# Splitting the first batch's norm and gate between GpSimd and VectorE, and the first maxima in two bank pairs

## What was changed

The first batch's norm and gate, 46 parts now, are put on two engines by a table: parts whose operands are all in SBUF and that are no reductions go to GpSimd between its `low_parts`, statistics, reductions, reciprocals and one shift of bits stay on VectorE. Compound operations are split, since GpSimd gets only plain ones: a comparison is a subtraction and a comparison with zero there, and `scalar_tensor_tensor` becomes two operations, for the second batch on VectorE too. Each part waits for all earlier parts of both engines. The `rank` job moves from step 6 to step 15 of pair 14.

```diff
-FRONT_VECTOR = {(9, 0): ("statistics", 0), ..., (15, 2): ("owners", 1)}
+FRONT_WORK = (("vector", 9, 0, "statistics", 0), ("vector", 9, 1, "statistics", 1), ("vector", 9, 2, "statistics", 2),
+              ("vector", 9, 6, "spread", 0), ("vector", 9, 10, "spread", 1),
+              ("pool", 9, 14, "widen", 0), ("vector", 9, 14, "halve", 0),
+              ("pool", 10, 1, "root", 0), ("pool", 10, 1, "root", 1), ("pool", 10, 2, "root", 2), ("pool", 10, 3, "root", 3),
+              ("pool", 10, 4, "apply", 0), ... ("pool", 10, 7, "apply", 3),
+              ("pool", 10, 8, "rows", 0), ("pool", 10, 10, "rows", 1), ("pool", 10, 12, "rows", 2), ("pool", 10, 14, "rows", 3),
+              ("pool", 13, 4, "multiply", 0), ("vector", 13, 6, "top", 0), ("pool", 13, 10, "subtract", 0),
+              ("vector", 13, 10, "sums", 0), ("vector", 13, 11, "invert", 0), ("pool", 13, 12, "values", 0),
+              ("vector", 13, 14, "sums", 1), ("pool", 14, 2, "ratio", 0), ("vector", 14, 1, "best", 0),
+              ("pool", 14, 5, "margin", 0), ("pool", 14, 5, "match", 0), ("vector", 14, 5, "first", 0),
+              ...
+              ("pool", 15, 14, "where", 1), ("pool", 15, 14, "passed", 0),
+              ("vector", 15, 13, "owner", 0), ("pool", 15, 15, "owner", 1))
...
-        f.then(dve, nc.vector.tensor_tensor(square, root, root, ALU.mult))
-        f.then(dve, nc.vector.scalar_tensor_tensor(out=square, in0=square, scalar=-0.5, in1=variance, ...))
-        f.then(dve, nc.vector.scalar_tensor_tensor(out=root, in0=square, scalar=1.5, in1=root, ...))
+    then(unit.tensor_tensor(square, root, root, ALU.mult))
+    then(unit.tensor_tensor(square, square, variance, ALU.mult))
+    then(unit.tensor_scalar(square, square, -0.5, 1.5, ALU.mult, ALU.add))
+    return unit.tensor_tensor(root, root, square, ALU.mult)
...
+    def compared(out, left, right, op):
+        if name == "vector":
+            return unit.tensor_tensor(out, left, right, op)
+        then(unit.tensor_tensor(out, left, right, ALU.subtract))
+        return unit.tensor_scalar(out, out, 0.0, None, op)
+
+    f.wait_before(engine, b, f.number(kind, k))
...
+            for pp in range(PAIRS):
+                for s in range(PCH):
+                    low_parts(PCH * pp + s)
+                    ...
+                    front_at(nc, pool, "pool", f, pp, s)
```

```diff
+        early_mps = [mps[:], pair_bank[:].rearrange("p n c -> p (n c)")]
+        p1_banks = [sps[:, k // 2, k % 2 * 512:(k % 2 + 1) * 512] for k in range(4)]
+        hi1, lo1 = ph[:, 0:2, :], ph[:, 2:4, :]
...
+                if early and item >= 2:
+                    pe.wait_ge(s_mx, item - 1)
+                if not early:
                     pe.wait_ge(s_mx, item)
+                out = early_mps[item % 2] if early else mps[:]
...
+            for k in range(4):
+                project(1, k, p1_banks[k]).then_inc(s_misc, 1)
...
-            for t in range(PRO_V + 2):
-                if t < PRO_V:
-                    early_values(t)
-                if P1_TILE <= t < P1_TILE + 4:
-                    pe.wait_ge(s_used, 4 + t - P1_TILE)
-                    project(1, t - P1_TILE, misc[:]).then_inc(s_misc, 1)
...
+            early_values(0)
+            early_values(1)
+            pe.wait_ge(s_used, 4)
+            for t in range(LEAD_M):
+                if t == TB + 1:
+                    pe.wait_ge(s_used, PRO_MISC)
+                maxima(t)
+                if t == TB:
+                    pe.wait_ge(s_ident, 1)
+                    turn_maxima(0, PRO_MISC - 1, TB)
+                early_values(t + 2)
```

More of the change, by code:

```diff
@@ L38 @@
 PRO_MISC = 9
-P1_TILE = 8
 PRO_V = T
+assert LEAD_M + 2 == PRO_V
 JOBS = {0: ("values", 0), 1: ("maxima", 1), 2: ("project", 0), 4: ("project", 1), 6: ("project", 2), 8: ("project", 3),
         10: ("maxima", 0), 11: ("turn", 0), 12: ("add", 0), 13: ("turn", 1), 14: ("add", 1), 15: ("values", 1)}
[L46 to L56, removed]
@@ L57 @@
-FRONT_SCALAR = {(13, 8): "products", (14, 2): "logits"}
+FRONT_JOBS = {(10, 15): ("turnx", 0), (11, 15): ("turnx", 1), (12, 15): ("mix", 0), (14, 15): ("rank", 0)}
+FRONT_WORK = (("vector", 9, 0, "statistics", 0), ("vector", 9, 1, "statistics", 1), ("vector", 9, 2, "statistics", 2),
+              ("vector", 9, 6, "spread", 0), ("vector", 9, 10, "spread", 1),
+              ("pool", 9, 14, "widen", 0), ("vector", 9, 14, "halve", 0),
+              ("pool", 10, 1, "root", 0), ("pool", 10, 1, "root", 1), ("pool", 10, 2, "root", 2), ("pool", 10, 3, "root", 3),
+              ("pool", 10, 4, "apply", 0), ("pool", 10, 5, "apply", 1), ("pool", 10, 6, "apply", 2), ("pool", 10, 7, "apply", 3),
+              ("pool", 10, 8, "rows", 0), ("pool", 10, 10, "rows", 1), ("pool", 10, 12, "rows", 2), ("pool", 10, 14, "rows", 3),
[3 more added lines that the diff above has]
+              ("pool", 14, 5, "margin", 0), ("pool", 14, 5, "match", 0), ("vector", 14, 5, "first", 0),
+              ("pool", 14, 9, "match", 1), ("vector", 14, 8, "second", 0), ("pool", 14, 12, "match", 2),
+              ("vector", 14, 11, "first", 1), ("pool", 14, 15, "match", 3), ("pool", 14, 15, "count", 0),
+              ("pool", 15, 0, "share", 0), ("vector", 15, 1, "total", 0), ("pool", 15, 4, "share", 1),
+              ("vector", 15, 4, "weight", 0), ("pool", 15, 5, "over", 0), ("vector", 15, 5, "tally", 0),
+              ("pool", 15, 8, "summed", 0), ("vector", 15, 7, "tally", 1), ("pool", 15, 11, "place", 0),
+              ("vector", 15, 10, "where", 0), ("pool", 15, 14, "where", 1), ("pool", 15, 14, "passed", 0),
+              ("vector", 15, 13, "owner", 0), ("pool", 15, 15, "owner", 1))
@@ L85, in first_job, with front_job, spreads @@
     return PRO_MISC + sum(len(jobs_of(i)) for i in range(pp))
+def front_job(kind, k):
+    for (pair, slot), job in FRONT_JOBS.items():
+        if job == (kind, k):
+            return first_job(pair) + jobs_of(pair)[slot][2]
 def projected(pp):
     return first_job(pp) + 1 + max(number for kind, _, number in jobs_of(pp).values() if kind == "project")
+def spreads(a, pairs):
+    return 96 * pairs - (64 if a == 0 else 0)
 def value_tile(j):
@@ L143, in __init__, with then, number, parts_before @@
         self.rows = [sb("rows0", [P, 2, TB, ROW], F32)]
[L144 to L153, removed]
+        self.s_wg, self.s_w1, self.s_const, self.s_gexp = sem("s_wg"), sem("s_w1"), sem("s_const"), sem("s_gexp")
+        self.s_chain = {"vector": sem("s_vector_chain"), "pool": sem("s_pool_chain")}
+        self.s_part = [{"vector": sem("s_vector_part"), "pool": sem("s_pool_part")}, {"vector": sem("s_late_part")}]
+        self.steps = {"vector": 0, "pool": 0}
+    def then(self, engine, name, ins):
+        self.steps[name] += 1
+        ins.then_inc(self.s_chain[name], 1)
+        engine.wait_ge(self.s_chain[name], self.steps[name])
+    def number(self, kind, k):
+        return [work[3:] for work in FRONT_WORK].index((kind, k))
+    def parts_before(self, b, name, number):
+        return sum(b == 1 or work[0] == name for work in FRONT_WORK[:number])
+    def wait_before(self, engine, b, number):
+        for name, done in self.s_part[b].items():
+            before = self.parts_before(b, name, number)
+            if before:
+                engine.wait_ge(done, before)
+    def wait_part(self, engine, b, kind, k):
+        number = self.number(kind, k)
+        name = FRONT_WORK[number][0] if b == 0 else "vector"
+        engine.wait_ge(self.s_part[b][name], self.parts_before(b, name, number + 1))
 FRONT_CONSTANTS = 9
@@ L196, with root_of @@
 REFINED = 3
-def root_of(nc, dve, f, tiles, step):
+def root_of(nc, unit, then, f, tiles, step):
     variance, root, square = f.mv[:, tiles, 1], f.rstd[:, tiles], f.square[:, tiles]
     if step == 0:
[L203 to L208, removed]
-        f.then(dve, nc.vector.tensor_tensor(square, root, root, ALU.mult))
[L210 to L213, removed]
@@ L216, in shift_of @@
[L216 to L222, removed]
+        return unit.tensor_scalar(root.bitcast(I32), square.bitcast(I32), -1.0, float(HALF_ONE), ALU.mult, ALU.add)
+    then(unit.tensor_tensor(square, root, root, ALU.mult))
+    then(unit.tensor_tensor(square, square, variance, ALU.mult))
@@ new lines, in root_of, with halve_of, shift_of @@
+    then(unit.tensor_scalar(square, square, -0.5, 1.5, ALU.mult, ALU.add))
+    return unit.tensor_tensor(root, root, square, ALU.mult)
+def halve_of(nc, f, tiles):
+    return nc.vector.tensor_scalar(f.square[:, tiles].bitcast(I32), f.mv[:].bitcast(I32)[:, tiles, 1], 1, None,
+                                   ALU.logical_shift_right)
+def shift_of(nc, unit, then, f, tiles):
+    then(unit.tensor_tensor(f.shift[:, tiles], f.mv[:, tiles, 0], f.rstd[:, tiles], ALU.mult))
+    return unit.tensor_scalar(f.shift[:, tiles], f.shift[:, tiles], -1.0, None, ALU.mult)
@@ L224, in statistics_of, with spread_of, front_part @@
+def statistics_of(nc, f, tiles):
     for t in tiles:
```

(212 more changed lines are left out.)

122 lines of the change are left out of this document (65 added, 57 removed).

## The computation

```python
x = layernorm(x + (softmax(q @ k.T / 8) @ v) @ Wo + bo)          # first norm
q, k, v = split(x @ wqkv.T, 3)                                  # 8 columns each
attn = softmax(q[..., :, None] * k[..., None, :], axis=-1)      # 8 x 8 for each token
logits = einsum('bsej,bsj->bse', attn, v)
top_logits, idx = top_k(logits, 2)                              # the gate
scores = softmax(top_logits)
# each token is sent to its 2 experts: silu(a) * g @ w2[e].T, weighed by scores, summed
x = layernorm(x + combined)
```

## Where the time went without the edit

| what | value |
|---|---|
| median of 3 runs | 889.66 us (889.03 to 890.5) |
| the profiled execution | 888.91 us, span 887.2 us |
| busy, share of span | PE 87%, DVE 67%, ACT 76%, POOL 74% |
| `low_parts`, POOL L764, 128x1024 | 256 of 2137 ns, 543.1 us |
| maxima, DVE L814, 128x1024 | 256 of 1221 ns, 312.6 us |
| the two exponentials, ACT L670 and L671 | 256 each, 1121 and 1116 ns |

### Its profile

How to read it: one execution, slowest core, us unless ns; L and a number is a source line. 1 busy time by engine, 2 the same in 40 slices (tenths; PEclk the granted TensorE clock), 3 DMA queues, 4 the chain that set the end, 5 groups by cost and what they waited for, 6 DMA issues and landing times. The chain is left out here.

```text
span 887.2 us, 22214 instructions
## 1 busy us (share of the span) xinstructions
PE 772.4 (87%) x9180; PEld 527.8 (59%) x9180; DVE 591.6 (67%) x971; ACT 675.2 (76%) x832; POOL 658.6 (74%) x376
## 2 busy tenths in 40 slices
PE   1669999999999999999988799999978872699990
PEld 0225566666665656666655466666645662699990
DVE  4556666666666666666778877667787528655773
ACT  2659998989899998999986689998957872244451
POOL 2869987878788888888876669887957886674440
PEclk9999999999999999999998999999989995699995
DMA  4330319213030303022140121230300013321212
GB/s 169 71 75 2 75 30 176 53 35 73 5 73 5 76 2 75 16 63 48 29 106 4 37 73 37 73 78 31 76 1 2 5 38 90 91 80 50 80 37 83
DMA packets 43138, 49.30 MB, mean 56 GB/s; under 512 B 6785, under 2 KB 27655, under 8 KB 42912
## 3 DMA queue, kind: packets, MB, share of 16 engines
q1 hardware_dynamic: 40032, 43.58, 20.5%
q0 software_dynamic: 2496, 4.24, 1.4%
q10 hardware_dynamic: 512, 0.07, 0.0%
HBM read 14.28 MB, written 9.25 MB: 27 GB/s over the span
## 5 line engine op out<-in xcount | busy, mean ns | idle before, releaser
L764 POOL TENSOR_TENSOR pl<-p,ph 128x1024 f16<-128x1024 f32 x256 | 543.1, 2137 | 120.3 <-ACT ph L671 120.0
L814 DVE TENSOR_REDUCE mx<-mps 128x1 f32<-128x1024 f32 x256 | 312.6, 1221 | 130.0 <-PE mps L513 128.0
L670 ACT ACTIVATE p<-sps,escale 128x1024 f32<-128x1024 f32 x256 | 287.1, 1121 | 81.4 <-PE sps L499 68.7
L671 ACT ACTIVATE ph<-sps,escale 128x1024 f16<-128x1024 f32 x256 | 285.7, 1116 | 0.0
L586 PE MATMUL ops<-v,ph 128*128 128x65 f16 x2048 | 216.6, 194 | 6.4 <-DVE ao L849 6.3
L588 PE MATMUL ops<-v,ph 128*128 128x64 f16 x2048 | 216.3, 195 | 0.0
L590 PE MATMUL ops<-v,pl 128*128 128x65 f16 x2048 | 215.8, 193 | 0.0
L586 PEld LDWEIGHTS ops<-v,ph 128*128 128x128 f16 x2048 | 192.1, 97 | 39.8 <-issue 7.2
L588 PEld LDWEIGHTS ops<-v,ph 128*128 128x128 f16 x2048 | 191.3, 98 | 30.1 <-issue 1.1
L498 PE MATMUL sps<-q_hh,k_hl 128*128 128x512 f16 x512 | 197.6, 386 | 4.0 <-ACT ph L671 3.7
L499 PE MATMUL sps<-q_lm,k_h 65*128 65x512 f16 x512 | 197.8, 386 | 0.0
(11 more groups left out here) (192 smaller groups left out, 964.0 us busy)
## 6 DMA issues: line engine op xcount, KB each, us to landing
q_hh<-hi SPq DMA_DIRECT2D x64, 128.0 KB, 2.4
q_lm<-lo SPq DMA_DIRECT2D x32, 128.0 KB, 2.4
k_hl<-hi SPq DMA_DIRECT2D x32, 128.0 KB, 2.4
k_hl<-lo SPq DMA_DIRECT2D x32, 128.0 KB, 2.4
k_h<-hi SPq DMA_DIRECT2D x32, 128.0 KB, 2.5
sorted<-pad SPq DMA_DIRECT2D x1, 2990.0 KB, 19.9
xb<-sorted SPq DMA_DIRECT2D x46, 65.0 KB, 2.0
v<-in_w1T SPq DMA_DIRECT2D x8, 352.0 KB, 3.4
```

The source lines that it names most:

```text
L670: nc.scalar.activation(p32[:, n % 4, :], sps[:, n % 2, :], ACT.Exp, bias=EXP_BIAS, scale=escale[:, 0:1])
L671: nc.scalar.activation(ph[:, n % 4, :], sps[:, n % 2, :], ACT.Exp, bias=EXP_BIAS, scale=escale[:, 0:1]).then_inc(s_exp, 1)
L764: nc.gpsimd.tensor_tensor(pl[:, n % 4, :], p32[:, n % 4, :], ph[:, n % 4, :], ALU.subtract).then_inc(s_subp, 1)
L814: nc.vector.tensor_reduce(mx[:, i // TB, i % TB:i % TB + 1], mps[:], AX.X, ALU.max).then_inc(s_mx, 1)
```

## Timing with the edit

Change in run time: -2.8%.

The changed kernel takes 865.82 us, median of 9 runs (860.21 to 866.78); the kernel before, on the same chips, 890.36 us, median of 10 (888.1 to 893.24). The ratio is 0.9722, with a 95% interval of 0.9702 to 0.9741: 24.5 us less. In the profiled executions the span falls from 887.2 to 864.7 us, 22.5 us.

A forecast was written before the change was run, and what follows sets the result against it. Bounds: one shared bank pair in the prologue, TensorE in mid-loop with VectorE's tiny operations stretched, GpSimd at the loop's end. 11 + 8 + 3 - 1.5 = 20.5 us gained, so 869 us, 8 times in 10 between 859 and 880.

The forecast's parts named there:

- Prologue: Before the loop: with two bank pairs VectorE alone paces the fourteen first maxima, first GpSimd subtraction near 53; 11 us gained.
- Norm: First batch's norm in the loop: 11.6 us lost and about 3 behind it; half comes back, 8 us gained.
- Gate: First batch's gate, late in the loop: about 10 us lost to VectorE's chains, 8 go back; net 3 with pair 13.
- Second batch: On VectorE: square root, shift and places split into more operations, all on the closing chain; 1.5 us lost.
- The strongest way to a slower kernel: Some 50 small GpSimd operations at 1 us each delay subtractions TensorE waits for by 50 us: 908 us; slower, chance 0.05.

## Afterwards

### Why the prediction was right in the sum and wrong in its terms

The main cause of the 24.5 us is the loop, not the prologue. In the kernel before, VectorE's small element-wise operations with operands only in SBUF waited for the end of the GpSimd instruction that ran, up to 2.05 us for 128x8 values that take 0.17 us without it; reductions of 128x64 and the reciprocal of 128x8 did not (0.22 and 0.20 us beside GpSimd and without it). The maxima stood behind the waiting ones, and TensorE behind the maxima. In the pair of heads that holds most of the norm, TensorE's idle time fell from 7.8 to 2.8 us and its busy time from 45.0 to 39.8, as the granted clock rose from 0.87 to 1.00. With the new prologue and all norm and gate parts back on VectorE the kernel took 888.35 us, the same as before (888.91 on that chip). With only the norm's parts on GpSimd it took 871.24 us. And with all parts on VectorE but GpSimd's subtractions cut in halves it took 878.98: the longest waits were halved, and 9.4 us came back. The parts also moved to new places in the loop, and what that is worth by itself was not run.

The Trainium skill, on the page "SBUF — State Buffer", section "SBUF: two separate sides", says that VectorE with two SBUF inputs or in a two-port mode and GpSimd take one pair of ports for a whole instruction, and that the other is blocked. The halved subtractions agree with it: 2.06 us became 1.08. The Trainium skill's page "Perfetto Trace Analysis", section "Optimizing Scalar/DVE Operations", warns that moving work between the two engines might not help; here it did, by 21.4 us by the traces (the start of pair 9 to the end of the loop took 298.6 us before and 277.2 after).

Point by point (pair 1 is the second of the 16 pairs of heads, as they count from 0; times at its start and at others' are those of VectorE's first maximum there):

- **Prologue, 11 us forecast: 4.3 measured at the start of pair 1.** This is the step that failed. With two bank pairs the fourteen first maxima were to follow each other at VectorE's own pace, and they do: they come 1.13 us apart and end at 47.4, 13.8 us earlier. What was forecast as the end of the chain, the first GpSimd subtraction near 53, came at 57.79, because the forecast left out VectorE's low part of the second batch's inputs. The change puts it behind the maxima, where GpSimd computes without pause: 8.14 us instead of 1.47, and the exponentials wait for it. The first exponential came 6.2 us earlier than before. With that one operation ahead of the maxima it came 10.9 us earlier, near the 11, and the kernel took 860.53 us. Nearly 2 us more were lost behind the first exponential, in this kernel and in the changed one alike (about 45.5 us from there to pair 1 instead of 43.6); it goes with TensorE's clock, which stays at its lower level for 8.4 and 8.5 us behind that point instead of 1.1, but no run shows that the clock is the cause. The forecast had read the stretching of such operations in the loop and not asked where the change makes it anew.
- **Norm, 8 us forecast: 13.4 to the start of pair 11, 14.9 with pairs 11 and 12.** The mechanism was right, the term was sized too small. The price of GpSimd was put at 12 us from the 2137 ns of a 1024-column subtraction. Summed from the trace it is 9.3: 14 operations of 0.20 us, two of about 0.25, 8 pieces of 0.45 and four copies of 0.62. GpSimd had been idle 18.9 of the 52.8 us of pair 10, and TensorE waits for it only 2.6 us there now; the forecast took half of the loss as gone again. A copy of 512 columns costs 0.62 us and not half of 2137 ns. And the loss before the change was larger than the 11.6 us that were read from 450 to 500 us: pairs 9 and 10 took 94.4 us, and take 81.0 now.
- **Gate, 3 us forecast: 6.5 measured (1.1 in pair 13, 5.4 in the last two).** The small GpSimd operations of pairs 14 and 15 take 0.20 to 0.67 us, most about 0.3, so the estimate of 0.25 held, and GpSimd's busy time rose by 10.2 us in the last two pairs. But GpSimd was not at its limit over these pairs: the 18.78 of 20 us came from 700 to 720, behind the gate's last operation, and over the last two pairs it had been busy 63.3 of 83.9 us. And VectorE's busy time there fell by 20 us, where 10 us were taken as lost.
- **Second batch, 1.5 us lost: 2.8 measured.** The chain of waits shows 0.67 us more in the norm and 0.88 in the gate, as forecast, from the split operations. 0.9 more is the output product, 2.09 us instead of 1.17: the granted clock is 0.50 there, where it was 1.00 before, after a last stretch of the loop in which TensorE was busy 14.03 of 20 us (680 to 700). With all parts on VectorE the product took 1.17 again, and the second batch lost 1.3 us. The rest was not traced further.
- **The strongest way to a slower kernel**, small GpSimd operations of 1 us each with their waits, did not come: most take 0.20 to 0.45 us, and only three of 128x512, in pair 13, over 1 us.

So 11 + 8 + 3 - 1.5 was measured as 4.3 - 0.4 + 14.9 + 6.5 - 2.8 = 22.5 in spans; the -0.4 is pairs 1 to 8, which the forecast left alone. That 869 us came within 3.2 us of the result is luck in part: a prologue nearly 7 us too high met a loop 10 us too low.

### What to carry to other kernels

When an element-wise operation of VectorE is ten times longer in one place than in another (here 2.05 and 0.17 us), with no idle time before it, look what GpSimd runs at that moment: here the time was a wait. Such work can go to GpSimd itself, where one cost 0.20 to 1.26 us here and fitted into idle time of that engine, or into a stretch where GpSimd is idle; the reductions and the operations that read PSUM lost nothing here and stayed. And when a change packs GpSimd more tightly, look for the VectorE operations with SBUF operands that end up beside it: one of them cost this change 4.7 us.
